# Two output projections of a decoder layer, from fp32 products to three products of fp16 parts

## The edit

Both output weights are split into fp16 parts in the first loop, by one more conversion each on ScalarE and on VectorE, scaled by 16 as the other weights are; the biases are scaled too, and the residual sum takes the scale out. ScalarE's copy of the turned context now writes the high part in fp16, and a new subtraction on VectorE takes the low part from PSUM. Each projection is six fp16 products instead of two in fp32 (the profile shows an fp32 one as two records).

```diff
-            t.cn = sb("cn_" + n, [P, KC, P])
+            t.cn = sb("cn_" + n, [P, 2, KC, P], F16)
...
             def by_token_biased(to, lhs, w, bias):
 
                 pe.matmul(to[:, 0:D], ones[:, :], bias, start=True, stop=False)
-                for c in range(KC):
-                    ins = pe.matmul(to[:, 0:D], lhs[:, c, :], w[:, c, :], start=False, stop=(c == KC - 1))
+                for n, (x_part, w_part) in enumerate(PARTS):
+                    for c in range(KC):
+                        ins = pe.matmul(to[:, 0:D], lhs[:, x_part, c, :], w[:, w_part, 3, c, :], start=False,
+                                        stop=(n == len(PARTS) - 1 and c == KC - 1))
                 return ins
...
                     pe.wait_ge(s["cn_o"], o + 1)
-                    by_token_biased(bank[1], no.cn, wself[:, 3, :, :], out_bias[:, 0, :]).then_inc(s["wo_o"], 1)
+                    by_token_biased(bank[1], no.cn, wself16, out_bias[:, 0, :]).then_inc(s["wo_o"], 1)
...
                     pe.wait_ge(s["cn_n"], cx + 1)
-                    by_token_biased(bank[2], nb.cn, wcross[:, 3, :, :], out_bias[:, 1, :]).then_inc(s["wo_n"], 1)
+                    by_token_biased(bank[2], nb.cn, wcross16, out_bias[:, 1, :]).then_inc(s["wo_n"], 1)
...
-                if 0 <= i - FIRST_CROSS < 3:
+                if 0 <= i - FIRST_CROSS < 4:
                     act.wait_ge(s["wcross_in"], 16)
                     high_weights(wcross16, wcross, i - FIRST_CROSS, 1)
+                if i - FIRST_CROSS == 4:
+                    high_weights(wself16, wself, 3, 1)
...
-                    act.activation(flat(t.cn[:, :, :]), src[:, 0:D], ACT.Copy).then_inc(s["cn_" + n], 1)
+                    act.activation(flat(t.cn[:, 0, :, :]), src[:, 0:D], ACT.Copy).then_inc(s["cn_high_" + n], 1)
...
-                if 0 <= part < 3:
+                if 0 <= part < 4:
                     low_weights(wcross16, wcross, part, 1, 4 + part)
+                if part == 4:
+                    low_weights(wself16, wself, 3, 1, 4 + part)
...
+            def low_normalised(t, n, src, tile):
+                dve.wait_ge(s["cn_high_" + n], tile + 1)
+                dve.tensor_tensor(flat(t.cn[:, 1, :, :]), src[:, 0:D], flat(t.cn[:, 0, :, :]), ALU.subtract)\
+                   .then_inc(s["cn_" + n], 1)
...
             low_keys_of_mem(range(2, 9))
+            low_normalised(no, "o", bank[1], 0)
             for r in range(STEPS):
...
-                    summed_o = residual(bank[1], x_o[:, o % 2, :], no)
+                    summed_o = residual(bank[1], x_o[:, o % 2, :], no, 1.0 / W_SCALE)
...
                     stats(no, "o", halves_o)
                     if o == 0:
                         low_keys_of_mem(range(9, 10))
+                if cx is not None:
+                    low_normalised(nb, "n", bank[2], cx)
                 if ga is not None:
                     dve.wait_ge(s["h0"], ga + 1)
                     round_h[0].maxima(hh[:, 0, :])
...
                     round_h[0].divide(hh[:, 0, :])
                     round_h[1].exponents()
+                nxt = tile_of(r + 1, NORM1)
+                if nxt is not None:
+                    low_normalised(no, "o", bank[1], nxt)
                 if dn is not None and cx is not None:
                     summed_f = output_sum()
```

More of the change, by code:

```diff
@@ L69 @@
     "mt_ps_a mt_a score_a0 score_a1 exp_a0 exp_a1 pv_a ct_a tok_a ctxn_a ctx_out0 ctx_out1 "
-    "x_in0 x_in1 att_in0 att_in1 cn_ps_o cn_o wo_o stat_o rstd_o shift_o x1 xt_ps_b xt_high_b xt_rest_b xt_b sums_done "
+    "x_in0 x_in1 att_in0 att_in1 cn_ps_o cn_high_o cn_o wo_o stat_o rstd_o shift_o x1 xt_ps_b xt_high_b xt_rest_b xt_b sums_done "
     "mem_in0 mem_in1 mem_in2 mem_in3 mem_high mem_split kv_ps kv_high k_low q_ps_b q_b q_rest_b q_low_b v_b max_ps_b0 max_ps_b1 max_b0 max_b1 mt_ps_b mt_b "
-    "score_b0 score_b1 exp_b0 exp_b1 pv_b ct_b tok_b ctxn_b cn_ps_n cn_n wo_n stat_n rstd_n "
+    "score_b0 score_b1 exp_b0 exp_b1 pv_b ct_b tok_b ctxn_b cn_ps_n cn_high_n cn_n wo_n stat_n rstd_n "
     "x2_norm xq_c xt_ps_c xt_high_c xt_rest_c xt_c gate0 up0 gate1 up1 tanh0 tanh1 h0 h1 rnd0 rnd1 hf0 hf1 "
@@ L158, in build @@
         wcross = sb("wcross", [P, 4, KC, D])
-        wself16 = sb("wself16", [P, 2, 3, KC, D], F16)
-        wcross16 = sb("wcross16", [P, 2, 3, KC, D], F16)
+        wself16 = sb("wself16", [P, 2, 4, KC, D], F16)
+        wcross16 = sb("wcross16", [P, 2, 4, KC, D], F16)
         wraw = sb("wraw", [P, PIECES, PIECE])
@@ L542, in _ @@
             pe.wait_ge(s["sums_done"], 1)
+            pe.wait_ge(s["w_split"], 3 + 4 + 1)
             keys_values("attention")
@@ L1165, in _ @@
                     out_rows = small_sb[:, SMALL["bo"].start:SMALL["bout"].stop]
-                    dve.tensor_copy(flat(out_bias)[high, :], out_rows[high, :])
-                    link(dve.tensor_copy(out_high[low, :], out_rows[low, :]))
-                    dve.tensor_tensor(flat(out_bias)[low, :], out_rows[low, :], out_high[low, :], ALU.subtract)\
+                    dve.tensor_scalar(flat(out_bias)[high, :], out_rows[high, :], W_SCALE, None, ALU.mult)
+                    link(dve.tensor_scalar(out_high[low, :], out_rows[low, :], W_SCALE, None, ALU.mult))
+                    dve.scalar_tensor_tensor(flat(out_bias)[low, :], out_rows[low, :], W_SCALE, out_high[low, :],
+                                             ALU.mult, ALU.subtract)\
                        .then_inc(s["sums_done"], 1)
                 part = i - 1 - FIRST_CROSS
-                if 0 <= part < 3:
+                if 0 <= part < 4:
                     low_weights(wcross16, wcross, part, 1, 4 + part)
+                if part == 4:
+                    low_weights(wself16, wself, 3, 1, 4 + part)
                 if 0 <= p < PIECES:
@@ L1332, in _ @@
                     dve.wait_ge(s["wo_n"], cx + 1)
-                    summed_n = residual(bank[2], x1[:, cx % 3, :], nb)
+                    summed_n = residual(bank[2], x1[:, cx % 3, :], nb, 1.0 / W_SCALE)
                 if sc is not None:
```

## The computation

```python
    def _L0_attn_ref(x, Wq, bq, Wk, bk, Wv, bv, Wo, bo, et_gate, is_gate, time_bias):
        ...
        attn = jax.nn.softmax(scores, axis=-1)
        context = jnp.matmul(attn, V)
        context = context.transpose(0, 2, 1, 3, 4).reshape(Bb, Tt, D)
        return context @ Wo.T + bo

    def _L0_xattn_ref(xq, xkv, Wq, Wkv, Wout, bout):
        ...
        att = jax.nn.softmax(jnp.einsum('bxhd,byhd->bhxy', q, k) * scale, axis=-1)
        x = jnp.einsum('bhxy,byhd->bxhd', att, v).reshape(B, SQ, H)
        return x @ Wout.T + bout

    x = _layernorm(x + _L0_attn_ref(x, ...), axis=-1)
    x = _layernorm(x + _L0_xattn_ref(x, ctx_1024, ...), axis=-1)
    x = _layernorm(x + _L0_ffn_ref(x, ...), axis=-1)
    return x
```

## The kernel as it stood

| | |
|---|---|
| time, median of 3 runs | 446.03 us (445.58 to 446.25) |
| the profiled execution | 447.92 us, span of the slowest core 446.4 us |
| TensorE (PE) products | 402.1 us busy, 90% |
| VectorE (DVE) | 356.1 us, 80% |
| ScalarE (ACT) | 295.4 us, 66% |
| GpSimd (POOL) | 141.5 us, 32% |

### Profiler output for the unedited kernel

The page is one execution under the profiler, slowest core; times in us unless marked ns, Lnnn a source line. Parts: engine busy times, 40 slices in busy tenths (PEclk is TensorE's granted clock), DMA queues, the critical chain, the costliest instruction groups (busy, mean ns, idle before and its releaser), DMA issues. The chain is left out here.

```text
span 446.4 us, 14661 instructions; the slowest of 8 cores (438.6 to 446.4 us)
## 1 busy us (share of the span) xinstructions
PE 402.1 (90%) x5856; PEld 292.8 (66%) x5856; DVE 356.1 (80%) x965; ACT 295.4 (66%) x597; POOL 141.5 (32%) x259
## 2 busy tenths in 40 slices
PE   6779999998999977789999999999999999998893
PEld 6457676676677865556767776777777777665362
DVE  3579999999974243687999999999999999998481
ACT  2668878789797657554676767676677767763022
POOL 3022322423211432013145325532543354234401
PEclk9699999999999999998999999999999999999699
DMA  7962131331222110000011011001100100000000
GB/s 158 306 205 28 13 73 15 66 69 15 33 54 26 38 40 14 22 25 26 2 37 37 2 38 37 14 25 37 37 14 26 37 13 2 13 14 13 1 13 24
DMA packets 42599, 18.58 MB, mean 42 GB/s; under 512 B 34082, under 2 KB 40482, under 8 KB 42404
## 3 DMA queue, kind: packets, MB, share of 16 engines
q1 hardware_dynamic: 42532, 17.64, 16.2%
HBM read 13.44 MB, written 4.19 MB: 40 GB/s over the span
## 5 line engine op out<-in xcount | busy, mean ns | idle before, releaser
L128 DVE TENSOR_REDUCE mx<-scores 128x8 bf16<-128x1024 f32 x64 | 75.9, 1210 | 1.4 <-PE scores L104 1.3
L104 PE MATMUL scores<-wgu,xqt 128*128 128x352 f16 x384 | 67.2, 313 | 0.0
L110 ACT ACTIVATE e<-scores 128x1024 f32<-128x1024 f32 x64 | 62.4, 1037 | 3.6 <-PE scores L104 2.7
L110 ACT ACTIVATE q<-work,qk_scale 128x256 f16<-128x256 f32 x96 | 41.9, 473 | 14.4 <-PE work L104 14.4
L104 PEld LDWEIGHTS scores<-wgu,xqt 128*128 128x128 f16 x384 | 35.8, 98 | 15.9
L134 POOL TENSOR_TENSOR var_f<-mv_f,eps 128x1 f32<-128x1 f32 x16 | 3.9, 246 | 122.8 <-DVE mv_f L113 122.8
L110 ACT ACTIVATE scores<-bias_kq 128x1024 f32<-128x1024 f32 x32 | 32.8, 1024 | 13.8 <-DVE mx L128 13.7
L110 ACT ACTIVATE hqt<-work 128x384 f16<-128x384 f32 x64 | 27.8, 487 | 14.9 <-PE work L104 14.9
L104 PE MATMUL work<-e,v 128*32 128x128 f32 x1024 | 36.5, 277 | 0.7 <-ACT e L110 0.7
L104 PE MATMUL work<-wdn,hqt 128*128 128x256 f16 x288 | 36.3, 273 | 0.0
L122 DVE SCALAR_TENSOR_TENSOR hh<-th,scores 128x352 f32<-128x352 f32 x32 | 16.7, 521 | 20.3 <-ACT th L110 20.3
(11 more groups left out here) (157 smaller groups left out, 1001.3 us busy)
## 6 DMA issues: line engine op xcount, KB each, us to landing
wraw<-w_ffn SPq DMA_DIRECT2D x3, 768.0 KB, 13.3
x_o<-x SPq DMA_DIRECT2D x16, 128.0 KB, 2.3
ctx_dram<-ctx SPq DMA_DIRECT2D x16, 128.0 KB, 3.3
wraw<-ctxt SPq DMA_DIRECT2D x4, 512.0 KB, 5.0
att<-ctx_dram SPq DMA_DIRECT2D x16, 128.0 KB, 2.1
out<-y_sb SPq DMA_DIRECT2D x16, 128.0 KB, 1.7
xt_a<-xt SPq DMA_DIRECT2D x3, 512.0 KB, 15.0
wcross<-w_cross SPq DMA_DIRECT2D x1, 1024.0 KB, 18.9
```

The lines of the kernel that those rows point to most:

```text
L104: return self.carry(self.engine.matmul(*args, **kwargs))
L110: return self.carry(self.engine.activation(*args, **kwargs))
L128: return self.carry(self.engine.tensor_reduce(*args, **kwargs))
```

## A guess before measuring

VectorE and TensorE were both taken as nearly full in the steady step. Sum: 446.0 + 1.7 (late first projection) + 0.5 (full steps) + 0.2 (conversions, filling steps) = 448.4 us, range 445.6 to 452.6.

## On the chip

The kernel now needs 0.74% more time.

The changed kernel takes 449.61 us against 446.25 us before in the same comparison, a ratio of 1.0074 (95% interval 1.0050 to 1.0098): slower by 3.4 us. The profiled execution took 449.23 us, with a span of 447.7 us on its slowest core. One execution, at 461.04 us, fell into a slower state in which cores of one die show a lower granted clock; ratios and means over executions leave such executions out.

What follows compares the result with a forecast made beforehand.

Steps and rivals of the forecast that it cites:

- The late first projection: Start of second loop: first self projection waits for its subtraction behind memory tile 8's low keys; 2.0 less 0.29, 1.7 us.
- Full steps longer by 0.04 us each: About 13 full steps: subtractions, 0.82 us a pair, nearly all fit VectorE's 0.78 us of tanh pauses; 0.5 us more.
- The saving of a projection on TensorE: Each projection, twice a step: six fp16 products need about 0.74 us against 1.03 us for four fp32 records, 0.29 less.
- The weight conversions and the filling steps: Two extra weight conversions and the steps filling the pipeline: an allowance of 0.2 us.
- The strongest way to the other side: TensorE sets the tanh's time, subtractions hidden: 0.29 us off 16 steps, 4.6 us, against 1.7 late; about 443.1 us.
- The upper end of the range: Full steps: a VectorE without any pause stretches each step by a subtraction's full 0.4 us; sets 452.6 us.

## Looking back

### Why the prediction was right in its main step, and where it missed

The forecast was a slower kernel, by 2.4 us (448.4 us): 1.7 us for a late first projection, 0.5 us for the full steps, 0.2 us for two extra weight conversions and the steps in which the pipeline fills. It came out 3.4 us slower.

The main cause of the 3.4 us is the place of one instruction. The subtraction for the first self projection stands on VectorE behind the low keys of memory tile 8, and TensorE waits 1.92 us for it at the start of the second loop. Moving that one instruction ahead brings the kernel from 1.0074 to 1.0016 of the time before (0.9992 to 1.0039). Putting only that wait into the kernel before, with no subtraction and no fp16 product, costs 0.51% (0.28 to 0.75%). Leaving out all the later subtractions also brings the kernel near the time before (1.0010), but in another way: in the full steps they cost 1.49 us, which in the changed kernel the shorter products pay back.

In what follows a residual is VectorE's sum behind an output projection, times are counted from the first making of the output biases near the end of the first loop, and "14 steps" runs from the second to the last cross residual, on the core that is quickest in them.

- **The late first projection, forecast at 1.7 us (a start 2.0 us late, less 0.29 us of shorter products).** Right in mechanism, a little large in size. From the end of ScalarE's copy to the first product it now takes 2.24 us (154.10 to 156.34), against 0.17 us before (154.71 to 154.88): 2.07 us later. The kernel before had:

```profile
154.32 0.39 ACT L110 ACTIVATE cn_o<-work 128x256 f32<-128x256 f32 x1
...
156.37 0.41 DVE L134 TENSOR_TENSOR r_o<-work,x_o 128x256 f32<-128x256 f32 x1
```

  The first self residual comes only 1.45 us later (34.88 against 33.43 us), since before the change VectorE still had the low keys of the same memory tile ahead of it when the products ended, and took up the residual 0.46 us after them (155.91 to 156.37; now 0.03 us). That lag was left out of the forecast. The 1.45 us are kept: the quickest core carries 1.46 us at the second cross residual (71.97 against 70.51 us).

- **Full steps longer by 0.04 us each, 0.5 us in all.** Right in kind: the subtractions take the place of VectorE's pauses before its products with the gate's tanh, which fall from 9.2 us to 0.9 us between 240 and 420 us. The step hardly grew: 14 steps take 211.99 us against 211.92 us, 0.07 us in all. That the figure came out small is in part luck, as two effects cancel. The pair of subtractions costs 0.11 us a step (with it left out and the fp16 products kept, the 14 steps are 1.49 us shorter), not 0.04 us. The shorter products, whose saving the forecast thought mostly eaten by TensorE's own wait, give as much back: alone they shorten the 14 steps by 1.42 us, on the cores that keep the clock there. The subtractions alone, with fp32 products, lengthen them by 4.18 us. Those do not add. The wait for a subtraction falls on the cross projection, with no such wait for the self projection between 240 and 420 us (PEld; total us, times, longest):

```profile
PEld work L104 <- DVE cn_n L134: 5.5, 12, 0.5
```

  So the cross products start 0.28 us later after VectorE's first tanh product (1.86 against 1.58 us). At 1.03 us they also end 0.28 us later, and with the subtractions alone a step grew by 0.30 us, VectorE waiting 0.17 us for the residual and 0.22 us for the tanh. At 0.82 us they end 0.07 us later, and neither pause is there.

- **The saving of a projection on TensorE, taken as 0.29 us from half the span of twelve products.** It is 0.21 us (1.03 against 0.82 us): half the span of twelve (0.74 us) is less than the span of six. The step before the change held such a span of six fp16 products of this width, at 0.83 us:

```profile
337.80 0.83 PE L104 MATMUL work<-wdn,hqt 128*128 128x256 f16 x6
```

- **The weight conversions and the filling steps, 0.2 us.** The conversions cost nothing that shows: with the first subtraction moved ahead and the conversions kept, the first self residual came at 33.43 us, as before. What the forecast lacked was TensorE's clock in the filling steps, the first steps of the second loop. Before the change all eight cores reach the second cross residual within 0.04 us of each other. After it, seven of eight come late, on the mean of all by 1.02 us (72.99 less 71.97 us). One of them, core 1, by windows of 1 us (length; PE, PEld, DVE, ACT, POOL busy; granted clock; DMA):

```profile
176.00:177.00 1.00, 0.17 (x2) 0.16 (x3) 0.96 (x3) 0.77 (x2) 0.00 (x0) 1.00 0.00 0
177.00:178.00 1.00, 0.44 (x4) 0.20 (x2) 0.40 (x2) 0.74 (x3) 0.40 (x2) 1.00 0.00 0
178.00:179.00 1.00, 0.48 (x3) 0.37 (x4) 0.42 (x1) 0.67 (x3) 0.60 (x2) 0.83 0.40 116
179.00:180.00 1.00, 1.00 (x6) 0.44 (x3) 0.00 (x0) 0.00 (x0) 0.00 (x0) 0.50 0.45 147
180.00:181.00 1.00, 1.00 (x20) 0.67 (x20) 0.76 (x2) 0.00 (x0) 0.00 (x0) 0.50 0.00 0
```

  TensorE is busy for under half of three windows, and then the granted clock goes to 0.50, 1.2 instead of 2.4 GHz, while it works without a pause. The Trainium skill, "TensorE: Matmul & The Clock Gate", Part 1, says that the gate is a throttle which activity releases, and that it passes either half of the clock or all of it; 0.50 and 1.00 in these rows agree, and 0.83 is a window in which it changed.

  On three of the seven the clock had fallen once already, right behind the wait of 1.92 us. Yet with the wait alone one core in eight lost clock while the pipeline filled; with the first subtraction moved ahead four did, with the products alone or the subtractions alone two each. These are single executions. Over all executions on record the mean granted clock of a core was 0.989 before (25 executions), 0.987 with the wait alone (9), 0.986 with the subtraction moved (9) and 0.9825 with the whole change (5); the products alone and the subtractions alone had 0.987 against 0.988 for the kernel before beside them, which is hardly clear. So no single part explains the seven. That each leaves TensorE a little idler while the pipeline fills is a reading that was not shown, and which idle stretch tips the clock was not settled.

Together 1.46 us of late start, 1.02 us of clock on the mean core and 0.07 us in the full steps make 2.55 us, inside the 2.2 to 4.4 us that the ratio's interval leaves. Of the other 0.8 us some 0.5 us can be put down, as an estimate, to the metric being that of the slowest of eight cores: over the executions on record (25 before, 5 after) the mean core's span grew by 3.0 us, from 441.4 to 444.4 us, and the slowest core's by 3.4 us, from 444.7 to 448.2 us. The rest is not accounted for. That the forecast's sum came within 1.2 us is in part luck as well: the first two terms were 0.7 us too large together, and the third 0.8 us too small.

The strongest way to the other side that the forecast named, TensorE's saving reaching the end while the subtractions are hidden (443.1 us), does not hold while VectorE carries the subtractions. Without them it does in part: the fp16 products alone take 444.82 us, 0.9962 of before (0.9935 to 0.9990). The upper end of the range, 452.6 us, was named for a VectorE without a pause, and that danger is real: a second pair of subtractions costs 0.52 us in each step and brings the kernel to 1.0226 of before.

### What to carry to other kernels

When work moves to an engine with a fixed order, look first at the place where the pipeline fills: the new instruction may be ready early and still stand behind one that waits for something else. In the full steps, price added work against the pauses of that engine which it can fill, and remember that once they are used up the next addition is paid nearly in full: beside the fp16 products, the first pair of subtractions added 1.5 us to 14 steps, a second pair 7.3 us. Two halves of a change may also not add up: -1.42 and +4.18 us apart were +0.07 us together, since the one shortened the wait that the other made.

### What was not expected of the hardware

In the filling steps the profile before shows a granted clock of 1.00 on all eight cores. Every other kernel profiled showed falls to 0.50 there, on one to seven cores, even the one whose only change was a wait that made the first self residual 1.41 us late. An added VectorE subtraction from PSUM, recorded at 0.41 us, starts only 0.31 to 0.34 us ahead of the next instruction, as neighbours overlap; a second pair lengthened the step by 0.52 us, 0.26 us for each.
